# Latent matmuls of an attention in quarters and halves of the array, on two banks, with another order of the work and a fold in 22 jobs

### What is the reference?

```python
# attention, per batch b and head h (S = L = 128, K = 128, D_CQ = 192, D_C = R = 64)
q_hk  = (hidden_q @ Wq.T).reshape(B, S, H, K)
q_big = einsum('bshk,hkq->bshq', q_hk, w_kc_q)
q_big = apply_rope(q_big, sin_q, cos_q)          # halves of 96 channels are rotated
kv_r  = apply_rope(kv_c, sin_k, cos_k)
q_r   = einsum('bshq,hqr->bhsr', q_big, W_qr)
k_r   = einsum('bld,hdr->bhlr', kv_r, W_kr)
scores = einsum('bhsr,bhlr->bhsl', q_r, k_r)
attn  = softmax(scores)
ctx_c = einsum('bhsl,bld->bhsd', attn, kv_r)
ctx   = einsum('bhsd,hkd->bhsk', ctx_c, w_kc_kv) -> (B, S, H*K)
out   = ctx @ Wo.T
```

### Which lines change?

The latent matmuls of a group become eight on 64x64 quarters of the array and four on halves (64 rows by 128 columns), written to two PSUM banks; the channels of a group are reordered for that (64 of each head, then the remaining 32 of each). All twelve are issued together ahead of the transposes; the scores come next, the context last. Scores, context and transposed probabilities move to other banks. The fold of Nw goes in 4 jobs, that of Mw in 12, so there are 22 side jobs, four in a step until they are done; zeros in Nw are made by a scale of 0 or 1 on the copy, and the fill from DRAM is gone. Four pairs of heads' weights can be held instead of two, since the transposed input has a tile of its own (xw).

```diff
         Mw = sb("Mw", [P, KM, 2, NH * HQ])
-        Nw = sb("Nw", [P, G, 2, 4, P])
+        Nw = sb("Nw", [P, G, 2, 2 * P])
+        xw = sb("xw", [P, 2048])
         Pw = sb("Pw", [P, NH // 2, DM])
...
+        wqr_both = wqr_s.rearrange("p (a n) -> p a n", a=2)
+        wqr_main = wqr_both[:, :, 0:NH * DC].rearrange("p a (h j) -> p a h j", h=NH)
+        wqr_rest = wqr_both[:, :, NH * DC:NH * HQ].rearrange("p a (h j) -> p a h j", h=NH)
...
-        side = row("P", *range(4)) + row("KV", 0, 1) + row("N", *range(2 * QC)) + row("M", *range(NH))
+        side = row("P", *range(4)) + row("KV", 0, 1) + row("N", *range(G)) + sum(
+            (row("M", 2 * g, 2 * g + 1) + row("R", g) for g in range(G)), [])
         side_pos = {job: j for j, job in enumerate(side)}
-        per_step = len(side) // (T - 1)
+        per_step = -(-len(side) // (T - 1))
...
 
-        scores_of = ps[:, 3:5, 0:256].rearrange("p e (i n) -> p e i n", i=2)
-        context_of = ps[:, 7, 256:512]
+        scores_of = ps[:, 4:6, 0:256].rearrange("p e (i n) -> p e i n", i=2)
+        latent_of = ps[:, 2:4, 0:P]
+        context_of = ps[:, 3, 256:512]
+        turned, merged = ps[:, 7, :], ps[:, 7, 0:DM]
...
             def load_m(m):
-                s = m % 2
+                s = m % 4
                 if m == 0:
                     sp.wait_ge(dve_free, freed[("DT", T // 2 - 1)][1])
-                if m >= 2:
-                    sp.wait_ge(side_m, side_pos[("M", 2 * m - 3)] + 1)
-                sp.dma_start(mring[:, s, 0:2 * DM], w_q[:, 2 * m:2 * m + 2, :]).then_inc(ld[f"m{s}"], 16)
-                sp.dma_start(mring[:, s, 2 * DM:MRING], w_kcq[:, 2 * m:2 * m + 2, :]).then_inc(ld[f"m{s}"], 16)
+                if m == 2:
+                    sp.wait_ge(pe_job, pos[("Z", CI - 1)] + 1)
+                if m >= 4:
+                    sp.wait_ge(side_m, side_pos[("R", (m - 4) // 2)] + 1)
+                sp.dma_start(pairs[s][:, 0:2 * DM].rearrange("p (h n) -> p h n", h=2),
+                             w_q[:, 2 * m:2 * m + 2, :]).then_inc(ld[f"m{s}"], 16)
+                sp.dma_start(pairs[s][:, 2 * DM:MRING].rearrange("p (h n) -> p h n", h=2),
...
             stage(0)
-            sp.wait_ge(pe_job, pos[("Z", CI - 1)] + 1)
-            sp.dma_start(nw_flat, zeros).then_inc(ld["zero"], 16)
             for t in range(1, T):
                 stage(t)
-                for m in range(2, NH // 2):
-                    if side_pos[("M", 2 * m - 3)] // per_step == t - 1 and side_pos[("M", 2 * m - 3)] % per_step < 2:
-                        load_m(m)
+                if t == 2:
+                    load_m(2)
+                    load_m(3)
                 store_x1(t - 1)
                 if t == 1:
                     sp.wait_ge(side_m, side_pos[("P", 3)] + 1)
                     sp.dma_start(wqr_s, w_qr).then_inc(ld["wqr"], 16)
...
                     once(ld["wqr"], 32)
-                    for i in range(2):
-                        for ab in range(2):
-                            g = 2 * (c % 2) + i
-                            col = ab * NH * HQ + (QC * g + c // 2) * P
-                            last = mm(o[:, (2 * i + ab) * P:(2 * i + ab + 1) * P], wqr_s[:, col:col + P],
-                                      wkr_s[:, (HG * g + c // 2) * DC:(HG * g + c // 2 + 2) * DC])
+                    for ab in range(2):
+                        v = o[:, ab * 2 * P:(ab + 1) * 2 * P]
+                        for e in range(2):
+                            for i in range(2):
+                                h = HG * c + 2 * i + e
+                                mm(v[i * DC:(i + 1) * DC, e * DC:(e + 1) * DC], wqr_main[:, ab, h, :],
+                                   wkr_s[:, h * DC:(h + 1) * DC])
+                        for i in range(2):
+                            h = HG * c + 2 * i
+                            last = mm(v[i * DC:(i + 1) * DC, P:2 * P],
+                                      wqr_rest[:, ab, h:h + 2, :].rearrange("p h j -> p (h j)"),
+                                      wkr_s[:, h * DC:(h + 2) * DC])
                 elif kind == "M":
-                    m = c // 2
-                    once(ld[f"m{m % 2}"], 32 * (m // 2 + 1))
-                    w = mring[:, m % 2, :]
-                    for k in range(KM):
-                        last = mm(o[:, k * DQ:(k + 1) * DQ], w[:, c % 2 * DM + k * P:c % 2 * DM + (k + 1) * P],
-                                  w[:, 2 * DM + c % 2 * DQ:2 * DM + (c % 2 + 1) * DQ])
+                    once(ld[f"m{c % 4}"], 32 * (c // 4 + 1))
+                    for e in range(2):
+                        for k in range(KM):
+                            last = mm(o[:, (2 * e + k) * P:(2 * e + k + 1) * P],
+                                      pairs[c % 4][:, e * DM + k * P:e * DM + (k + 1) * P],
+                                      pairs[c % 4][:, 2 * DM + e * DQ:2 * DM + e * DQ + P])
+                elif kind == "R":
+                    for h in range(HG):
+                        w, e = pairs[(2 * c + h // 2) % 4], h % 2
+                        for k in range(KM):
+                            last = mm(o[:, (2 * h + k) * DC:(2 * h + k + 1) * DC],
+                                      w[:, e * DM + k * P:e * DM + (k + 1) * P],
+                                      w[:, 2 * DM + e * DQ + P:2 * DM + (e + 1) * DQ])
                 last.then_inc(side_m, 1)
...
                     for c in range(QC):
-                        col = (QC * g + c) * P
                         for kk in range(KM):
-                            last = mm(ps[:, ab, c * P:(c + 1) * P], Mw[:, kk, ab, col:col + P],
-                                      x1T[:, kk, bass.ts(t, P)], kk == 0, kk == KM - 1)
+                            last = mm(ps[:, ab, c * P:(c + 1) * P], mw_tiles[:, 2 * kk + ab, g, c, :], x1T[:, kk, bass.ts(t, P)],
+                                      kk == 0, kk == KM - 1)
                 last.then_inc(xa_s, 1)
 
             def to_latent(k, g):
+
                 pe.wait_ge(radd, k + 1)
-                need(pe, qev, k)
-                Q = ps[:, 2, :]
+                need(pe, cte, k - 1)
+                pe.sem_inc(pe_passed, 1)
                 for ab in range(2):
-                    q = rq[:, g % 2, ab]
-                    mm(Q[:, 0:P], Nw[:, g, ab, 0, :], q[:, 0, :], ab == 0, False)
-                    mm(Q[:, P:2 * P], Nw[:, g, ab, 3, :], q[:, 2, :], False, False)
-
-            def to_latent_halves(g):
-                Q = ps[:, 2, :]
+                    for c, r in ((0, 0), (1, 1), (1, 0), (0, 1)):
+                        rows, cols = slice(r * DC, (r + 1) * DC), slice(c * DC, (c + 1) * DC)
+                        mm(latent_of[cols, r, :], Nw[rows, g, ab, cols], rq[rows, g % 2, ab, c, :], ab == 0, False)
                 for ab in range(2):
-                    q = rq[:, g % 2, ab]
-                    mm(Q[DC:P, 0:P], Nw[:, g, ab, 1, DC:P], q[:, 1, :], False, ab == 1)
-                    last = mm(Q[0:DC, P:2 * P], Nw[:, g, ab, 2, 0:DC], q[:, 1, :], False, ab == 1)
+                    for r in range(2):
+                        rows = slice(r * DC, (r + 1) * DC)
+                        last = mm(latent_of[:, r, :], Nw[rows, g, ab, P:2 * P], rq[rows, g % 2, ab, 2, :],
+                                  False, ab == 1)
                 last.then_inc(qmm, 1)
...
 
-            def turn_prob(k, g):
+            def turn_prob(k, t, g):
                 pe.wait_ge(nrm, k + 1)
                 need(pe, pte, k)
+                if g == 0:
+                    need(pe, ln2, 4 * t - 3)
                 for h in range(HG):
-                    last = pe.transpose(ps[:, 5, h * P:(h + 1) * P], prob[:, g % 2, h, :], ident[:, :])
+                    last = pe.transpose(turned[:, h * P:(h + 1) * P], prob[:, g % 2, h, :], ident[:, :])
...
                 if g == 0:
-                    need(pe, ln2, 4 * t - 3)
                     pe.wait_ge(kvs_s, t + 1)
                 for i in range(HG // 2):
...
                     if weights:
-                        turn_prob(k - 2, (g - 2) % G)
+                        turn_prob(k - 2, t if g >= 2 else t - 1, (g - 2) % G)
                     ffn_at(2)
                     if latents:
-                        to_latent_halves((g - 1) % G)
+                        scores(k - 1, t if g >= 1 else t - 1, (g - 1) % G)
+                    ffn_at(3)
                     if weights:
                         context(k - 2, t if g >= 2 else t - 1, (g - 2) % G)
-                    ffn_at(3)
-                    if latents:
-                        scores(k - 1, t if g >= 1 else t - 1, (g - 1) % G)
                     ffn_at(4)
...
-                    for (p0, p1), tile, dst, frm in pieces[c // 2]:
-                        last = act.activation(nv[p0:p1, 4 * (c % 2):4 * (c % 2) + 4, tile, dst], src[p0:p1, :, frm],
-                                              ACT.Copy)
+                        act.wait_ge(keep_s, 2 * HG)
```

(101 more changed lines are left out.)

### What does the profiler show before the change?

One profiled execution on the slowest core, in us unless ns is written; L12 is line 12 of the kernel. 1 busy time (PEld: TensorE's weight loads), 2 busy tenths in 40 slices (PEclk: granted clock), 3 DMA queues, 4 the chain that ended last, 5 costly groups with the idle time before them and its releaser, 6 DMA issues.

```text
span 540.9 us, 9798 instructions
## 1 busy us (share of the span) xinstructions
PE 437.8 (81%) x3248; PEld 360.2 (67%) x3248; DVE 399.3 (74%) x734; ACT 314.3 (58%) x728; POOL 216.1 (40%) x157
## 2 busy tenths in 40 slices
PE   4979931848688685868999999999999999998733
PEld 1435621727577474756888988888988888897512
DVE  1867699796999999996564677776767777677453
ACT  2646995686999988986143453534355353435310
POOL 2300009793978979780323222223222223323010
PEclk9989975787896979889999999999999999999865
DMA  8952538031110223123000000000000000000000
GB/s 291 362 221 79 161 99 268 26 92 47 50 39 21 70 67 118 53 74 123 19 1 1 11 2 21 0 0 19 0 19 0 19 0 0 19 0 21 0 10 10
DMA packets 18795, 32.92 MB, mean 61 GB/s; under 512 B 2129, under 2 KB 11729, under 8 KB 17937
## 3 DMA queue, kind: packets, MB, share of 16 engines
q1 hardware_dynamic: 18768, 32.59, 18.1%
HBM read 26.26 MB, written 6.32 MB: 60 GB/s over the span
## 4 chain that ended last, share of the span: by engine, by line
PE 40%; issue 19%; ACT 15%; DVE 14%; DMA 6%; POOL 4%; SPq 1%; DVEq 0%; POOLq 0%; ACTq 0%
PE ps L398 32%; PE ps L505 5%; DMA ud_t<-ud_dram 4%; ACT hc L831 4%; ACT ps L823 2%; DVE reg_b L1227 2%; POOL reg_b L1056 2%; PE ps L602 2%; ACT reg_b L806 2%; ACT reg_b L918 1%; POOL small L1038 1%; DVE ps L1220 1%; DVE reg_b L1118 1%; DVE reg_b L1280 1%; DMA Nw<-x_fm 1%
## 5 line engine op out<-in xcount | busy, mean ns | idle before, releaser
L1033 POOL TENSOR_TENSOR reg_b<-reg_c,reg_a 128x1024 f32<-128x1024 f32 x56 | 130.5, 2372 | 60.7 <-DVE reg_c L1170 60.4
L1056 POOL TENSOR_TENSOR reg_b<-reg_b 128x768 f32<-128x768 f32 x32 | 58.0, 1812 | 140.1 <-DVE reg_b L1280 107.5
L398 PE MATMUL ps<-x1T,Mw 128*128 (+1 forms) x768 | 93.6, 278 | 0.6 <-ACT Mw L884 0.6
L831 ACT ACTIVATE hc<-reg_b,bc 128x512 f32<-128x512 f32 x112 | 79.8, 713 | 21.6 <-PE ps L505 18.3
L398 PEld LDWEIGHTS ps<-x1T,Mw 128*128 128x128 f32 x768 | 88.2, 192 | 4.3 <-ACT Mw L884 0.9
L505 PE MATMUL ps<-ident,hc 128*128 128x128 f32 x452 | 75.9, 318 | 15.3 <-ACT hc L831 15.1
L1227 DVE SCALAR_TENSOR_TENSOR reg_b<-reg_c,bc,ps 128x512 f32<-128x512 f32 x112 | 81.9, 736 | 0.0
L505 PEld LDWEIGHTS ps<-ident,hc 128*128 128x128 f32 x452 | 62.0, 165 | 26.2 <-ACT hc L831 25.1
L1220 DVE TENSOR_TENSOR ps<-ps,reg_b 128x512 f32<-128x512 f32 x96 | 65.8, 690 | 7.6 <-ACT ps L823 7.5
L823 ACT ACTIVATE ps<-reg_b 128x512 f32<-128x512 f32 x112 | 65.5, 586 | 4.1 <-POOL reg_b L1033 4.1
L918 ACT ACTIVATE reg_b<-ps,small 128x128 f32<-128x128 f32 x128 | 45.3, 366 | 38.8 <-DVE small L1285 38.2
(11 more groups left out here) (138 smaller groups left out, 705.8 us busy)
## 6 DMA issues: line engine op xcount, KB each, us to landing
reg_a<-a_dram SPq DMA_DIRECT2D x4, 1024.0 KB, 8.0
Mw<-w_o SPq DMA_DIRECT2D x1, 2048.0 KB, 15.9
ud_dram<-reg_b SPq DMA_DIRECT2D x4, 512.0 KB, 3.8
zs_dram<-x1T SPq DMA_DIRECT2D x4, 512.0 KB, 3.7
mring<-w_q SPq DMA_DIRECT2D x8, 256.0 KB, 2.9
ud_t<-ud_dram SPq DMA_DIRECT2D x8, 256.0 KB, 3.3
zs_t<-zs_dram SPq DMA_DIRECT2D x8, 256.0 KB, 2.7
Nw<-zeros SPq DMA_DIRECT2D x1, 2048.0 KB, 9.8
```

Of the source, the lines that this page charges most:

```text
L398: return pe.matmul(o, l, r, start=start, stop=stop)
L831: act.activation(hc[:, (n + 1) % WRING, :], H[:, n, :], ACT.Copy, scale=bc[:, t, s:s + 1]).then_inc(hc_s, 1)
L1033: pool.tensor_tensor(dA[:, g % RING], delta_r[:, bass.ds(t, 1), :].to_broadcast([P, SA, DI]), Abc[:, g * SA:(g + 1) * SA, :], ALU.mult).th ...
L1056: pool.tensor_tensor(rq[:, g % 2].rearrange("p a c n -> p (a c n)"), pc[:, g % 2].rearrange("p a c n -> p (a c n)"), psn[:, g % 2].rearran ...
```

### How fast was the old version?

| what | value |
|---|---|
| kernel time, median of 3 | 541.82 us |
| the profiled execution, its span | 540.9 us |
| PE busy | 437.8 us (81%) |
| DVE busy | 399.3 us (74%) |
| ACT busy | 314.3 us (58%) |
| POOL busy | 216.1 us (40%) |
| chain that ended last | PE 40%, issue 19%, ACT 15%, DVE 14%, DMA 6% |
| state products on DVE (L1220), 128x512, x96 | mean 690 ns |
| state sums on DVE (L1227), 128x512, x112 | mean 736 ns |
| window 300 to 500 us: PE, DVE, ACT busy | 195.10, 144.97, 91.23 us |
| zeros into Nw, one DMA of 2048 KB | 9.8 us to landing |

### What happened to the run time?

Faster: a run takes 1.6% less time than it did.

The changed kernel takes 533.4 us (median of 4 runs, 531.78 to 534.27) against 541.5 us before on the same chip. The ratio is 0.9837, with a 95% interval from 0.9814 to 0.986, so 8.1 us (1.6%) are gained. The profiled executions span 540.9 and 531.5 us.

The account below looks back on a forecast made before the run. TensorE was taken to set the pace of the attention and VectorE that of the scan. 541.8 us less 6 us in the attention and 3 net in the scan gave 533 us, 524 to 544 in 8 of 10 cases.

Parts of the forecast that it names:

- What bounds the two stages: Attention: TensorE sets the pace, busy 195.10 of 200 us; scan: VectorE, 22.8 us a step, except where ud_t comes late.
- Quarters bring no more than halves, so twelve small matmuls take 1.6 us: Attention, latent matmuls: about 0.12 us each plus a 0.12 us tail, 1.6 us a slot against 1.73 us before.
- One shared tail for scores and context: Attention: the eight matmuls of scores and context, now adjacent, share one tail; no separate gain was given.
- No wait ahead of the scores: Attention: the 0.29 us wait for the latents' copy goes, as transposes and a feed-forward step now lie between.
- 0.2 us a slot, 6 us over the attention: Attention: total gain counted for latent matmuls, shared tail and vanished wait, over 32 slots.
- Zeros' fill, 5 us: Scan: without the fill ahead of the first late ud_t, up to 6.7 us come back, of which 5 are counted.
- The load that had landed after 7.13 us: Scan: this late ud_t stays late, as the loads ahead of it stay; no gain counted.
- Two pairs of weights ahead of a later ud_t, 2 us: Scan: one later ud_t stands behind two pairs of weights instead of one, a loss of about 2 us.
- Scan in sum, 3 us: Scan: net gain of 3 us, from 5 us for the fill and a loss of about 2 us at a later ud_t.
- The slower case, 552 us: Attention: small matmuls at 0.09 us a record take 2.15 us a slot, 13 us more; slower by over 0.5% had 0.12.
- The faster case, about 524 us if all four quarters overlap: Attention, latent matmuls: if all four quarters overlapped, the kernel would fall to about 524 us; no separate chance given.

### Why the forecast of 533 us came out, and which of its steps did not

The time was 533.4 us against 541.5 us before, and 533 us was forecast. That the number came out is in part luck: several steps were wrong in mechanism or size, one cost was not counted, and the errors cancelled.

**Main cause.** The gain has two parts, and a loss stands against them. In the attention, where TensorE is busy 31 of the 31.6 us of a tile, the latent matmuls on quarters run four at a time: with the old matmuls put in the new order they took 0.99 us for the full ones and 0.59 us for the halves, 1.58 us in a slot, and on quarters and 64x128 halves they take 0.60 + 0.65 = 1.24 us. A tile fell from 31.63 to 30.89 us, the attention by 5.4 us, from 274.9 to 269.5. The new order alone brings nothing: with it and the old matmuls the attention took 275.1 us and the kernel 541.88 us against 542.16. In the scan, the zeros' fill of 2 MB no longer stands in SyncE's queue ahead of the load of ud_t: the old kernel with the fill merely moved behind that load took 538.6 us against 542.16 us, 3.6 us less. Most of that is lost again at a later load of ud_t, which comes late by 3.2 us, so the scan as a whole is 1.4 us shorter.

**What bounds the two stages: right.** The forecast said that TensorE sets the pace of the attention; it is busy 30.60 of the 30.89 us of a tile. It said that VectorE sets that of the scan, at 22.8 us a step where no load is late; such steps took 22.1 to 22.7 us.

**Quarters bring no more than halves, so twelve small matmuls take 1.6 us: wrong.** I took the two records of one f32 matmul as following each other on one part of the array while only a neighbour overlaps. The records show four quarters starting within 20 ns and the next four 0.11 us later, 27 ns a record, against 0.11 us for a full one and 0.05 us for a half. The twelve take 1.24 us. The kernel with all latent matmuls on quarters took 528.53 us although it issues four more of them in each slot. The order inside the block plays no part: with both matmuls of a quarter in a row the time was 533.42 us.

**One shared tail for scores and context: wrong.** The two have different shapes, and between them lies a change of shape with 0.202 us from record to record. Their busy time rose from 1.33 to 1.37 us in a slot.

**No wait ahead of the scores: right that the wait goes, too large in what it is worth.** The wait of 0.29 us seen at the weight loader was largely the change of the array's shape itself. Between the matmuls the gap was 0.310 us with the wait, and 0.20 us where only the shape changes; 0.11 us was gained, not 0.29.

**Not counted: changes of shape.** Each costs 0.09 us over the usual 0.11 us, and a slot has six of them instead of three, about 0.27 us. This ate what the faster quarters gave beyond the forecast. The old matmuls in the new order show it without quarters, with five changes in a slot: TensorE's idle time in a tile fell from 0.68 to 0.05 us, its busy time rose from 30.95 to 31.41 us, and the kernel stayed at 541.88 us against 542.16. The Trainium skill, page "TensorEngine Tiling (Array Packing)", section "Tiling Modes", says that a change of the tiling mode, not merely of the tile, drains the engine, and that tiles load weights and multiply in parallel. The traces agree with both: 0.20 us from record to record over a change, and four records in 0.11 us on quarters.

**0.2 us a slot, 6 us over the attention: right in sum, by luck.** The forecast's own terms make more: 1.73 - 1.6 = 0.13 us for the latent matmuls and 0.29 us for the wait are 0.42 us a slot even without the shared tail. Only 0.2 us was counted, and no reason was given. Measured are 0.74 us a tile, 0.18 us a slot, and 5.4 us from the first load of x1 to the last store.

**Zeros' fill, 5 us: right cause, too large.** The load of ud_t landed after 10.02 us behind the fill and after 3.2 us with the fill moved, so 6.8 us of that were the fill's, and the step got 3.4 us shorter. The rest was hidden, since VectorE had states of the step before still to work through when TensorE began to wait: TensorE waited 9.7 us for that load, VectorE then stood idle for 3.2 us. The Trainium skill, page "DMA: Bandwidth & Descriptors", section "Two DMAs through the same engine are not ordered", says that within one queue of one DMA engine descriptors start in order though they overlap; the landing behind the 2 MB, 10.02 us against 3.3 us for the median ud_t of the kernel before, agrees. The load that had landed after 7.13 us was forecast to stay late, and it did: 6.78 us, in a step of 27.29 us against 27.33.

**Two pairs of weights ahead of a later ud_t, 2 us: too small.** The step grew from 22.67 to 25.87 us, 3.2 us. The forecast had only the loads ahead of ud_t in view. With two pairs ahead of it ud_t landed after 4.55 us instead of 3.26, 1.3 us later. The queue also waited 6.3 us for the side job whose buffers those loads take, so ud_t was issued only 0.5 us ahead of the step's zs_t load instead of 2.4, another 1.9 us. With the last two pairs loaded behind ud_t the step took 22.23 us and the kernel 528.02 us, against 542.59 us for the kernel before on the same chip.

**Scan in sum, 3 us: about half of it.** From the second zs_t load to the first x1 load the scan took 171.69 us before and 170.27 us after, 1.4 us less: 3.4 back, 3.2 lost, and 1.2 in small differences of other steps. The profiled run of before was also 2.5 us later when the scan began. Two other kernels whose code is that of the kernel before up to there were 1.2 and 2.2 us earlier than that run, so most of the 2.5 us is the spread of that stage between runs. It is why the two profiles differ by 9.4 us and the medians by 8.1. Of these 8.1 us, attention and scan account for 6.8, and 1.3 us stay unexplained.

**The slower case, 552 us: did not come.** It supposed that all small matmuls go at 0.09 us a record. That figure was busy time over count in blocks of eight, in which the change of shape and the first start weigh most; the 24 records took 1.24 us, 0.05 us each.

**The faster case, about 524 us if all four quarters overlap: the overlap came, the time did not.** No working was given for it. The changes of shape stood against it, and TensorE's wait for the probabilities, 0.28 us in a tile. Even with all latent matmuls on quarters that wait rose to 0.80 us and the kernel took 528.53 us.

### What carries over to other kernels?

The f32 matmuls on 64x64 quarters ran here at four times the rate of full ones (four records in 0.11 us against one). It paid to split even the 64x128 ones, where that made one block of one shape out of two (1.03 us instead of 1.24). Count the changes of shape in a slot beside the matmuls, here at 0.09 us each. Before a gain on the busiest engine is summed up, look for the engine it will wait for next; here a tile already had a wait for the softmax, and a faster TensorE met it. In a queue that also carries a small load that the next step needs at once, put the large loads behind it: here 2 MB ahead of it cost 3.4 us of a step, and two pairs of weights that first had to wait for a buffer 3.2 us.

### What did the runs show of the hardware that was not expected?

- The order in which matmuls on different quarters are issued in a block of eight made no difference: 16 records in 0.60 us in turn and in 0.62 us with two on the same quarter in a row.
- A change of the array's shape costs the same 0.20 us between f32 records of 128 columns in each direction that was seen (full to half or quarter, quarter to half, row half to column half, half or quarter to full); the second start behind a change is later too, 0.21 us instead of 0.11 us after the first on 64x128, and 0.16 us on the quarters and on 128x64.
- Busy time over count gave 0.09 us a record for the 64x128 blocks, while their pace inside the block is two records in 0.11 us. For blocks as short as eight records the distances between starts gave the time that the blocks really took.
